# All sixteen scan decays through two PSUM buffers, and a softplus in two parts

## The diff under test

The two SBUF decay buffers go. All sixteen decays take turns in the two PSUM buffers in the order of the states, so decays 6, 7, 10 and 11 are no longer made ahead of their turn. ScalarE's softplus is cut: Abs and Exp stay before decay 12, and Relu, Identity and Ln come behind it. The lists of the other engines keep their order.

```diff
-SIDE_DECAY = (6, 7, 10, 11)
-DECAY_ORDER = (0, 1, 2, 6, 3, 7, 4, 5, 8, 9, 10, 11, 12, 13, 14, 15)
...
-        side = [sb(f"side{i}", [128, FLAT], F32) for i in range(2)]
...
         def decay_of(n):
-            return DEC_HOME[n][:, 0:FLAT]
+            return dec[n % 2][:, 0:FLAT]
...
         def released(eng, x, n):
-            back, p = DEC_PRIOR[n]
+            back, p = (0, n - 2) if n >= 2 else (1, n + STATES - 2)
...
                     a(ex[:, j, :], ps_j(j), ACT.Abs, bias=f.b.col(V_DTB, j)).then_inc(s_args, 1)
+                act.wait_ge(s_args, f.u * 2 * J + J)
+                a(ex[:, :, :], ex[:, :, :], ACT.Exp, scale=-1.0).then_inc(s_log1p, 1)
+
+            def f_soft_ln(f):
                 for j in range(J):
                     a(delta[f.buf][:, j, :], ps_j(j), ACT.Relu, bias=f.b.col(V_DTB, j)).then_inc(s_args, 1)
-                act.wait_ge(s_args, f.u * 2 * J + J)
-                a(ex[:, :, :], ex[:, :, :], ACT.Exp, scale=-1.0).then_inc(s_log1p, 1)
                 act.wait_ge(s_args, f.u * 2 * J + 2 * J)
...
-                    for n in DECAY_ORDER[2:]:
+                    for n in range(2, STATES):
                         if n == 3 and front is not None:
                             f_xpad(front)
...
                         if n == 12 and front is not None:
                             f_soft(front)
                         decay(x, n)
+                        if n == 12 and front is not None:
+                            f_soft_ln(front)
                         if n == 5 and front is not None:
                             f_silu(front)
...
             def scan(x, n):
                 dve.wait_ge(s_val, x.u * STATES + n + 1)
-                dve.wait_ge(s_dec, x.u * STATES + DECAY_POS[n] + 1)
+                dve.wait_ge(s_dec, x.u * STATES + n + 1)
```

More of the change, by code:

```diff
@@ L279, in units @@
             run.last(Unit(CHUNKS - 1, 1))
-        DECAY_POS = {n: i for i, n in enumerate(DECAY_ORDER)}
         SUM_POS = {n: i for i, n in enumerate(SUM_ORDER)}
[L283 to L287, removed]
         def decay_of(n):
-            return DEC_HOME[n][:, 0:FLAT]
+            return dec[n % 2][:, 0:FLAT]
         def flat(ap):
@@ L738, in front @@
                     rates()
-                    for step in (f_xpad, f_graw, f_silu, f_xdbl, f_soft):
+                    for step in (f_xpad, f_graw, f_silu, f_xdbl, f_soft, f_soft_ln):
                         step(f)
-                    for n in DECAY_ORDER[:2]:
+                    for n in range(2):
                         decay(f, n)
                 def main(self, x, tail, front, norm, logits):
-                    for n in DECAY_ORDER[2:]:
+                    for n in range(2, STATES):
                         if n == 3 and front is not None:
```

## What the kernel has to compute

```python
xp, z = jnp.split(x @ W_in.T, 2, axis=-1)
xc = silu(conv(xp) + conv_b)                 # 4 taps
dt, Bm, Cm = split(xc @ W_x.T)
dt = softplus(dt @ W_dt.T + b_dt)
dA  = exp(dt[..., None] * A)                 # the decay of each state
dBx = (dt * xc)[..., None] * Bm
h_t = dA_t * h_(t-1) + dBx_t                 # the scan, per channel and state
y = sum over states of h * C + xc * D
out = (y * silu(z)) @ W_out.T
```

## Baseline

| | |
|---|---|
| median of 3 runs | 2127.33 us (2126.84 to 2129.86) |
| profiled execution, its own time | 2129.77 us |
| its span | 2127.9 us |
| mean granted TensorE clock | 0.902 of full speed |
| PE busy | 1736.7 us (82%) |
| VectorE (DVE) busy | 1534.9 us (72%) |
| GpSimd (POOL) busy | 1422.0 us (67%) |
| ScalarE (ACT) busy | 1153.6 us (54%) |

### Profiler output for the unedited kernel

How to read it: one execution, slowest core, us unless ns; L and a number is a source line. 1 busy time by engine, 2 the same in 40 slices (tenths; PEclk the granted TensorE clock), 3 DMA queues, 4 the chain that set the end, 5 groups by cost and what they waited for, 6 DMA issues and landing times. The chain is left out here.

```text
span 2127.9 us, 22554 instructions
## 1 busy us (share of the span) xinstructions
PE 1736.7 (82%) x6576; PEld 1111.7 (52%) x6577; DVE 1534.9 (72%) x1466; ACT 1153.6 (54%) x2475; POOL 1422.0 (67%) x749
## 2 busy tenths in 40 slices
PE   8778658658665669999995788988888888888877
PEld 5445435435432457777774555555555555555535
DVE  2858878878879533333323599999999989998995
ACT  3468778777778111111111466666666666666640
POOL 0677877877878142222221499999999999998991
PEclk9889879889878779999997799999999999999998
DMA  4312112112111471000003222222222122222201
GB/s 140 120 69 81 36 58 96 40 58 95 41 65 36 113 214 53 24 26 24 24 24 119 92 93 93 93 92 92 92 92 89 66 87 92 92 92 92 92 35 35
DMA packets 48627, 163.03 MB, mean 77 GB/s; under 512 B 7309, under 2 KB 16664, under 8 KB 48568
## 3 DMA queue, kind: packets, MB, share of 16 engines
q1 hardware_dynamic: 44344, 153.66, 21.5%
q0 software_dynamic: 4224, 8.66, 1.4%
HBM read 151.60 MB, written 10.69 MB: 76 GB/s over the span
## 5 line engine op out<-in xcount | busy, mean ns | idle before, releaser
L407 POOL TENSOR_TENSOR c_val<-c_dx,c_rows 128x888 f32<-128x888 f32 x256 | 539.2, 2133 | 3.3 <-POOL c_dx L395 2.2
L486 PE MATMUL c_ps_y<-c_val,ident 128*128 128x444 f32 x1024 | 423.6, 560 | 22.3 <-DVE c_val L834 20.0
L829 DVE TENSOR_TENSOR_SCAN c_dec<-c_dec,c_val 128x888 f32<-128x888 f32 x192 | 385.1, 2006 | 57.3 <-ACT c_dec L730 49.3
L1649 DVE TENSOR_TENSOR_SCAN a_dec<-a_dec,a_val 128x888 f32<-128x888 f32 x128 | 257.4, 2011 | 92.7 <-ACT a_dec L1489 92.4
L486 PEld LDWEIGHTS c_ps_y<-c_val,ident 128*128 128x128 f32 x1024 | 198.7, 198 | 205.3 <-issue 161.1
L1152 POOL TENSOR_TENSOR a_val<-a_dx,a_rows 128x888 f32<-128x888 f32 x128 | 275.1, 2159 | 35.1 <-PE a_ps_y L1218 34.5
L1218 PE MATMUL a_ps_y<-a_val,a_half_id 128*128 128x444 f32 x512 | 241.5, 618 | 44.2 <-DVE a_val L1661 37.5
L1157 POOL TENSOR_TENSOR a_val<-a_val,a_rows 128x888 f32<-128x888 f32 x80 | 166.8, 2085 | 118.3 <-DVE a_val L1656 117.5
L412 POOL TENSOR_TENSOR c_val<-c_val,c_rows 128x888 f32<-128x888 f32 x64 | 182.8, 2856 | 62.6 <-DVE c_val L829 60.7
L834 DVE TENSOR_TENSOR c_val<-c_dec,c_rows 128x888 f32<-128x888 f32 x192 | 207.8, 1082 | 6.6
L2215 ACT ACTIVATE e_act_g<-e_ps_gu 128x384 f32<-128x384 f32 x88 | 43.1, 490 | 301.5 <-PE e_ps_gu L2161 301.5
(11 more groups left out here) (296 smaller groups left out, 3174.8 us busy)
## 6 DMA issues: line engine op xcount, KB each, us to landing
c_rows<-rows SPq DMA_DIRECT2D x128, 592.0 KB, 5.0
a_rows<-rows SPq DMA_DIRECT2D x64, 592.0 KB, 4.2
b_w_gate<-in_w_gate SPq DMA_DIRECT2D x8, 576.0 KB, 9.2
b_w_up<-in_w_up SPq DMA_DIRECT2D x8, 576.0 KB, 10.4
b_w_down<-in_w_down SPq DMA_DIRECT2D x8, 576.0 KB, 9.4
a_steps<-in_x SPq DMA_DIRECT2D x4, 864.0 KB, 4.5
a_work_gate<-in_x SPq DMA_DIRECT2D x4, 864.0 KB, 4.6
c_rows<-y_rows SPq DMA_DIRECT2D x4, 768.0 KB, 7.9
```

What stands on the lines that cost most here:

```text
L407: g.tensor_tensor(val[n % VALS][:, :, :], dx[x.buf][:, :, :], row(n, 0), ALU.mult).then_inc(s_val, 1)
L486: m = mm(ps_y[:, h, 0:YB], ident[:, :], v[:, h * YB:(h + 1) * YB], start=lead, stop=last)
L829: v_.tensor_tensor_scan(out, d, v, 0.0, ALU.mult, ALU.add).then_inc(s_scan, 1)
L1649: v_.tensor_tensor_scan(d, d, flat(val[n % VALS][:, :, :]), 0.0, ALU.mult, ALU.add).then_inc(s_scan, 1)
```

## Measured

Run time went up by 3.4%.

The kernel after took 2201.55 us (median of 4 runs, 2197.56 to 2205.39), the kernel before 2128.6 us beside it (2126.84 to 2133.37). The ratio is 1.0339, with a 95% interval of 1.0311 to 1.0367: 73 us slower.

A forecast was written before the change was run, and what follows sets the result against it. VectorE was taken to set the pace, PE close behind. Per unit +3.9 + 4.8 - 2.6 = +6.1 us in 15 units and -2.6 us in the last gave +89 us: 2218 us predicted, range 2180 to 2252.

The forecast's parts named there:

- The wait behind the silu: VectorE after state 5, during ScalarE's next-unit silu: waits 7.0 us in place of 3.1, +3.9 us in 15 units.
- The wait for softplus: VectorE's softplus part before scan 12: ScalarE needs 8.8 us against 4.0 us of scans, a new 4.8 us wait.
- The faster scans: Pooled scans 6, 7, 10, 11: with decays in PSUM, 2.0 us in place of 2.67, 2.6 us back per unit.
- a lower clock of PE: PE: longer idling may lower its granted clock now and then, costing some us more.
- What sets the pace: Last mixer phase: VectorE sets the pace, PE close behind; one unit of eight images takes 54.5 us.
- softplus and the convolution would slip into slack: Rival: ScalarE's softplus and PE's convolution slip forward, neither wait grows, 42 us gained, 2085 us; faster by over 0.2%: 0.06.
- sharing two PSUM buffers is costly as such: Follow-up rival: ScalarE waits everywhere for buffer release; 6 and 7 back in SBUF return half of 73 us; no chance given.

## Review

### Why the forecast of about 90 us slower came out at 73 us

The main cause of the 73 us is that decays 6 and 7 are no longer made before ScalarE goes into the next unit's silu. With only these two put back ahead of the silu in SBUF, the kernel took 2150.08 us beside 2135.49 us for the kernel before (ratio 1.0078 in place of 1.0339): some 56 us of the loss were gone by the ratios, 48.0 us by the profiled spans, and VectorE's wait behind the silu fell from 6.6 to 2.9 us in the mean.

**The wait behind the silu: right in mechanism and in size, with one effect left out.** The forecast said that VectorE would run out of decays at state 5 and wait 7.0 us in place of 3.1, as read in one unit. Over the 15 units the wait grew from 41.1 to 99.3 us, in the mean from 2.7 to 6.6: +58 us, just as forecast. The step that failed is that nothing else was to change there, so that +3.9 us a unit was the whole of it. Before, six of the fifteen units had a second wait, of 1.26 us ahead of scan 9, because two steps that ScalarE takes ahead of decay 9 (the copy of x_dbl and a step of a norm) had waited for PE. ScalarE and VectorE before:

```profile
1505.62 0.41 ACT L701 ACTIVATE c_xdbl<-c_ps 96x296 f32<-96x296 f32 x1 [1.14 <-PE c_ps L533]
1506.54 0.50 ACT L673 ACTIVATE c_behind_rstd<-c_ps,eps_ln 96x296 f32<-96x296 f32 x1 [0.51 <-PE c_ps L473]
...
1508.98 2.02 DVE L829 TENSOR_TENSOR_SCAN c_dec<-c_dec,c_val 128x888 f32<-128x888 f32 x1 [1.26 <-ACT c_dec L730]
```

After, decay 8 came later, these two steps found PE's results ready, and the second wait was gone: 7.6 us back. So the waits for decays together grew by 50.7 us (49.3 to 100.0) and not by 58.

**The wait for softplus: right.** Forecast 4.8 us, measured 4.54 in all 12 units of a 700 us stretch, or 68 us in 15 units. It has two causes, and the runs part them. 1.6 us is the decay 12 put in the middle of softplus: with softplus whole the wait was 2.94 us and the ratio 1.0253. The other 2.9 us come with decays 10 and 11: they now start only when a PSUM buffer is freed, and as their scans take 3.9 us a pair in place of 6.6, VectorE also comes to softplus earlier. With these two alone moved to PSUM the wait was 2.9 us, and the kernel was no slower (ratio 0.9977). The split alone, on the kernel before, cost nothing (ratio 0.9997, 0.9984 to 1.0009), since there VectorE came to softplus about as late as the delayed Ln.

**The faster scans: right in mechanism, short in size.** Forecast 2.6 us a unit or 42 us, measured 46.2 us (170.9 to 124.7 us for the 64 scans). The forecast took all four pooled scans as slow alike. Almost the whole excess was in 10 and 11, 6.6 us a pair in the mean: with those two alone moved to PSUM, scans 6 and 7 took 1.99 us from SBUF as well. The Trainium skill (SBUF — State Buffer, "SBUF: two separate sides") states that VectorE instructions with two SBUF inputs and GpSimd's contend for one port pair, an exclusive lock that one holds for a whole instruction. The traces agree: a scan with one input in PSUM takes 1.99 us beside the same GpSimd products, one with both in SBUF took up to 3.38 us in the mean, and GpSimd's pooled products went from 2856 to 2061 ns on average.

**The whole sum.** Forecast +58 +72 -42 = +89 us, rounded; measured +51 +68 -46 = +73 us. Each of the three terms was 4 to 7 us off, all towards too large a loss. The few microseconds added for a lower clock of PE were not needed. Its mean granted clock did fall from 0.902 to 0.888, but the stretch from the end of softplus to the next silu, which PE fills but for a gap of 2 us in every other unit, didn't grow: 34.7 us before and 34.4 after, in the mean of 14 stretches. What grew is the other half of the unit, from the silu to the end of softplus, from 20.6 to 25.8 us in the mean of 15. The ends of both halves in one unit follow, before (where the silu starts at 1554.83) and after; softplus ends where scan 12 begins:

```profile
1520.65 2.01 DVE L829 TENSOR_TENSOR_SCAN c_dec<-c_dec,c_val 128x888 f32<-128x888 f32 x1
...
1574.40 2.01 DVE L829 TENSOR_TENSOR_SCAN c_dec<-c_dec,c_val 128x888 f32<-128x888 f32 x1
```

```profile
1550.65 2.01 DVE L823 TENSOR_TENSOR_SCAN c_dec<-c_dec,c_val 128x888 f32<-128x888 f32 x1
...
1584.56 1.30 ACT L682 ACTIVATE c_xc<-c_ps,c_mb_vec 128x296 f32<-128x296 f32 x3 [4.07 <-PE c_ps L515]
...
1610.75 2.01 DVE L823 TENSOR_TENSOR_SCAN c_dec<-c_dec,c_val 128x888 f32<-128x888 f32 x1
```

In this unit PE's half took 34.18 us before (1520.65 to 1554.83) and 33.91 after, the other half 19.57 us before (1554.83 to 1574.40) and 26.19 after.

**What sets the pace.** The forecast named VectorE, with PE close behind. The traces fit a loop over both better: end of softplus, PE's output projection, sums, two projections and convolution, ScalarE's silu, the decays, scans 6 to 11, softplus. When VectorE's two softplus steps were moved behind scan 12, 3.1 us of its wait were filled with useful work in each unit, which would be 46 us if its list alone set the time. The kernel took 2190.94 us (ratio 1.0268), some 15 us less: the 4.54 us wait was gone, but VectorE waited 2.05 us per unit for PE's output projection and 1.33 us for decay 12 in its place. Softplus ended no sooner, 25.8 us behind the silu in both kernels.

**The rivals.** That softplus and the convolution would slip into slack and leave a gain of 42 us was refuted by both waits. That sharing two PSUM buffers is costly as such is refuted too: with only decays 10 and 11 moved to them the kernel was slightly faster (ratio 0.9977, 0.9963 to 0.9992). What 6 and 7 in PSUM would cost if they could still be made before the silu wasn't tried, as two buffers can't hold them that early.

### What to carry to other kernels

A second set of buffers can be worth more for what it lets an engine do early than for the bytes. Before such a set is removed, find the longest block of other work in the producer's list (here convolution wait, two table loads and silu) and count how many products the consumer has in stock when it begins. And when a wait is filled or removed, follow the loop through the other engines until the same point of the next unit: here only a third of the filled time came back.

### What the runs showed of the hardware that was not expected

- Whether scans with both inputs in SBUF are slow depends on what GpSimd does in that very moment. The same instruction took 1.99 us in states 6 and 7 of most units, where GpSimd stood waiting for scan 6 and could begin its product only beside scan 7 (the product took 3.68 us then, as in the line of the kernel before below). It took 3.38 us in the mean in states 10 and 11 with the decays 6 and 7 in PSUM and behind the silu, when GpSimd was working off a backlog. A price read as a mean over all four states (2709 ns) fits neither.

```profile
1554.94 3.68 POOL L412 TENSOR_TENSOR c_val<-c_val,c_rows 128x888 f32<-128x888 f32 x1 [3.55 <-DVE c_val L829]
```

- The loss is mutual and isn't bounded by the scan: giving 10 and 11 their SBUF buffers back in the kernel after removed 4.5 us of waiting per unit and gained nothing (ratio 1.0332 against 1.0339), because the two scans were 2.8 us longer in sum and GpSimd's own products came up to 2.8 us late.
